# Moving a wait on small loads behind the cross attention, and reordering the first ten microseconds, in a decoder layer on eight cores

## The chip, the cores and the metric

The kernel runs on all eight cores of one Trainium2 chip. Each core works on two of the sixteen samples and no core talks to another. The metric is device time in microseconds (us) of the slowest core. Inside a core five engines run side by side, each through its own list of instructions in order: TensorE (PE, with its weight loads as PEld), VectorE (DVE), ScalarE (ACT), GpSimd (POOL) and SyncE (SP, which here only issues transfers). They meet through semaphores.

## The reference

For each sample of 128 rows by 256 columns, in float32:

```
x = x + self_attention(layernorm(x))              # 16 heads of 16, causal softmax
x = x + cross_attention(layernorm(x), ctx)        # 16 heads of 16, no mask, biases
y = layernorm(x)
for l in (0, 1):
    h = shift_token(y)                            # half of the columns from the row above
    q, k, v = split(h @ wqkv[l])                  # 8 heads of 64
    q, k = l2norm(q) * q_scale[l], l2norm(k) * k_scale[l]
    q, k = rotary(q, k)                           # position factors cos, sin, scale
    y = y + local_attention(q, k, v) @ wo[l]
    h = layernorm(shift_token(y)) * ln_g + ln_b
    y = y + (a * gelu(g)) @ w2[l] + b2[l]         # a, g = split(h @ w1[l] + b1[l])
out = x + y
```

## The kernel before

Both samples of a core go through the same list of some 235 steps, `STEPS`. A second tuple, `TURNS`, says how many steps each sample takes in turn: the first number is for sample 0, the next for sample 1, and so on. `both_samples` merges the two lists by it, and each engine walks the merged list and runs those steps that are its own. So `TURNS` counts steps of every engine, and where one step is moved in `STEPS`, each step between its old and its new place changes its number in the list by one, and may then stand on the other side of a step of the other sample.

A step is written here with its sample in front and its phase and part behind: "0: scores 1 0" is sample 0, phase 1 (cross attention), quad 0. The attention phases are 0 (self), 1 (cross), 2 and 3 (local). In phases 0 and 1 the sixteen heads go in four quads. A quad passes through these steps:

- `scores` on PE (`wide_scores`, L357; in phase 0 a mask is added by a matmul first, L364) into one of two PSUM banks. From the third quad on it waits until the exponentials two quads back have read the bank: `pe.wait_ge(m.s_probs_ready, i - 1)` for j >= 2.
- `maximum` on DVE (L571), `exponentials` on ACT (four ACTIVATE and four reads of the accumulator, L742), `row sums` on DVE (a reciprocal, L589), `normalise probabilities` on POOL (L812).
- `transposes` on PE (L385), `read transposes` on DVE (L598), `attend` on PE (L401).

In phase 1 `cross projection` (PE, L300) and `cross queries` (DVE, two instructions, L562) stand ahead of the quads. `output projection` (PE, L424) and `add` follow them.

The start: DVE clears a tile `warm`. PE runs `WARMING` = 5 matmuls on it (L491, 128x256, float32), which have no use but to be work, and then waits for the identity matrix. SP issues all loads: x of both samples, the identity, the self-attention weights in two parts (L243, L244), the contexts and the rest. DVE takes statistics of x (L514, L516), POOL turns the variance into 1/sigma in `deviations` (L805, L807), DVE normalises (L534), PE transposes (L293), ACT copies the transposed rows out (L707), and PE projects queries and keys (`project self`, L300, 8 matmuls for each sample; the profile shows two instructions for each matmul in float32) and values (L307). POOL also clears `V`, `Vc` and a column of `xL` for each sample (`clear`, L817 to L819).

The rotary factors: step `rotary factors` of sample 0 waits on POOL for all small loads, `pool.wait_ge(ld_small, 16 * SMALL_LOADS)`, and multiplies the position table by the scales of both layers, 12 small instructions (L844, L846). They are first read in the first local layer, after the cross attention.

Of the kernel before, what the change touches and what calls it, by code (L numbers as in the profile page):

```python
# [21 lines left out]
ACT = mybir.ActivationFunctionType  # L22
# [3 lines left out]
P = 128  # L26
SAMPLES = 16
NS = SAMPLES // CORES
D = 256
# [32 lines left out]
ADD_LOCAL = (ADD_LOCAL0, ADD_LOCAL1)  # L62


WARMING = 5

STEPS = """
    statistics 0, deviations 0, normalise 0, clear, transpose rows 0, read rows 0, project self, self queries,  # L70
    project self values, self keys 0, self values, transpose context, self keys 1, scores 0 0, read context,
    rotary factors, scores 0 1, maximum 0 0, exponentials 0 0, scores 0 2, maximum 0 1, row sums 0 0,
    exponentials 0 1, normalise probabilities 0 0, transposes 0 0, maximum 0 2, row sums 0 1,
    normalise probabilities 0 1, scores 0 3, read transposes 0 0, exponentials 0 2, maximum 0 3, row sums 0 2,
    transposes 0 1, normalise probabilities 0 2, exponentials 0 3, context key projection, read transposes 0 1,
# [5 lines left out]
    transposes 1 0, exponentials 1 1, scores 1 3, row sums 1 1, normalise probabilities 1 1, read transposes 1 0,  # L81
    transposes 1 1, maximum 1 3, exponentials 1 2, row sums 1 2, attend 1 0, normalise probabilities 1 2,
    read transposes 1 1, exponentials 1 3, transposes 1 2, row sums 1 3, attend 1 1, read transposes 1 2, attend 1 2,
    normalise probabilities 1 3, add bias 0, transposes 1 3, read transposes 1 3, attend 1 3, read outputs 1,
    output projection 1, add 1, statistics 2, deviations 2, normalise 2, transpose rows 2, read rows 2,
    project keys 0, project queries 0, key squares 0, query squares 0, key sums 0, rotate keys 0, key norms 0,
    rotate queries 0, add keys 0, query sums 0, add queries 0, normalise keys 0, query norms 0, transpose queries 0,
# [42 lines left out]
def build_program(shapes):  # L130
    nc = bass.Bass("TRN2", target_bir_lowering=False)
    a = {k: nc.dram_tensor("in_" + k, shape, F32, kind="ExternalInput").ap() for k, shape in shapes.items()}
    out = nc.dram_tensor("out_0", (NS, P, D), F32, kind="ExternalOutput").ap()
    with ExitStack() as ctx:
        decoder(nc, ctx, a, out)
    return nc
# [9 lines left out]
def decoder(nc, ctx, a, out):  # L146
    def sb(name, shape, dtype=F32):
        return ctx.enter_context(nc.sbuf_tensor(name, shape, dtype))

    def sem(name):  # L150
        return ctx.enter_context(nc.semaphore(name))


    w_self = sb("w_self", [P, KT, 3 * D])
# [21 lines left out]
    own = sb("own", [P, QUAD])  # L176
    minus_half = sb("minus_half", [P, 2 * HEADS])

    warm = sb("warm", [P, 2 * P])
    warm_set = sem("warm_set")  # L180

    ld_ident, ld_mask, ld_self, ld_self_v, ld_self_out, ld_cross, ld_cross_out, ld_small = (
        sem(n) for n in ("ld_ident", "ld_mask", "ld_self", "ld_self_v", "ld_self_out", "ld_cross", "ld_cross_out", "ld_small"))
# [52 lines left out]
    with nc.Block() as block:  # L236
        @block.sync
        def _(sp):
# [1 line left out]
            sp.dma_start(samples[0].X[:], a["x"][0]).then_inc(samples[0].s_x_in, 16)  # L240
            sp.dma_start(samples[1].X[:], a["x"][1]).then_inc(samples[1].s_x_in, 16)
            sp.dma_start(ident[:], a["c_ident"]).then_inc(ld_ident, 16)
            sp.dma_start(w_self[:, :, 0:2 * D], a["w_self"][:, :, 0:2 * D]).then_inc(ld_self, 16)  # L243
            sp.dma_start(w_self[:, :, 2 * D:], a["w_self"][:, :, 2 * D:]).then_inc(ld_self_v, 16)  # L244
            for m in samples:
                sp.dma_start(m.C[:], a["ctx"][m.s]).then_inc(m.s_c_in, 16)
            sp.dma_start(own[:], a["c_own"]).then_inc(ld_mask, 16)
# [29 lines left out]
        def _(pe):  # L277
# [211 lines left out]
            pe.wait_ge(warm_set, 1)  # L489
            for _ in range(WARMING):  # L490
                pe.matmul(samples[0].T[:, 0:2 * P], warm[:, 0:P], warm[:], start=True, stop=True)  # L491
# [203 lines left out]

        @block.scalar
        def _(act):
            def read_context(m):
                act.wait_ge(m.s_c_bank, 1)
                act.copy(m.cT[:].rearrange("p t c -> p (t c)"), m.O[:, 0:D]).then_inc(m.s_cT_ready, 1)  # L700
# [81 lines left out]
            def gates(m, l, f):  # L782
# [6 lines left out]
                if FT * l + f >= 2:  # L789
                    act.wait_ge(m.s_hid_ready, FT * l + f - 1)  # L790
                act.activation(m.gate[f % 2][0:nf, :], bank[rows, at:at + P], ACT.Gelu,  # L791
                               bias=b_1[rows, l, 1, f:f + 1]).then_inc(m.s_gate_ready, 1)

            follow({"read context": read_context, "read rows": read_rows, "self queries": self_queries,
                    "self values": self_values, "context values": context_values, "exponentials": exponentials,
                    "read transposes": read_pT, "read outputs": read_outputs, "key squares": key_squares,
# [161 lines left out]
```

## Time and profile before

| what | us |
|---|---|
| median of three runs | 183.94 |
| lowest and highest | 183.80, 184.71 |
| span of the profiled execution, slowest core (core 2) | 185.8 |
| span of the fastest core in it (core 7) | 173.9 |
| busy in the slowest core: PE, DVE, ACT, POOL | 161.6, 92.5, 73.9, 65.8 |

No time of its own, beside the span, is given for the profiled execution; the span of its slowest core stands for it. It is 1.9 us, or 1.0%, above the median of the runs. The page describes core 2. The same execution can be read for the other seven cores too.

### The profile page before, as it was taken

What the parts mean: (1) busy time and instruction counts of PE and PEld (TensorE: products, weight loads), DVE (VectorE), ACT (ScalarE), POOL (GpSimd) and SP (SyncE); (2) the same over time, 40 slices, a digit from 0 to 9 for tenths busy, and PEclk for the clock granted to TensorE, in tenths of its full rate; (3) what the DMA queues carried; (4) which work ended last, traced back from release to release, by engine and by line L of the source; (5) the groups of instructions that cost most, each with busy time, mean ns of one, the idle gap of its engine ahead of it and who ended that gap; (6) DMA issues with size and microseconds to landing.
All of it is one profiled execution on the core that took longest, in us unless ns stands there. A gap on an engine that the chain in (4) does not pass through costs nothing.

```text
span 185.8 us, 3244 instructions; the slowest of 8 cores (173.9 to 185.8 us)
## 1 busy us (share of the span) xinstructions
PE 161.6 (87%) x878; PEld 110.0 (59%) x878; DVE 92.5 (50%) x217; ACT 73.9 (40%) x274; POOL 65.8 (35%) x95
## 2 busy tenths in 40 slices
PE   6469992999979999887997979999989879899994
PEld 5269321368655445553563757897654457778972
DVE  3504451435663586636995423634585952247430
ACT  0032680633114497003328762532421959415410
POOL 1600009443030267414887141400446492334000
PEclk9957997558996699979999999999999999999999
DMA  3888799999400000000000000000000000000001
GB/s 70 255 245 131 134 280 322 335 313 332 153 10 0 0 2 5 0 0 0 0 0 0 4 0 2 4 2 0 0 0 4 0 0 2 0 0 4 2 4 56
DMA packets 6449, 12.39 MB, mean 67 GB/s; under 512 B 1740, under 2 KB 5024, under 8 KB 5920
## 3 DMA queue, kind: packets, MB, share of 16 engines
q1 hardware_dynamic: 6432, 12.19, 22.4%
q8 instruction: 8, 0.13, 0.3%
q14 instruction: 9, 0.07, 0.1%
HBM read 11.92 MB, written 0.26 MB: 66 GB/s over the span
## 4 chain that ended last, share of the span: by engine, by line
PE 55%; DVE 11%; issue 8%; SPq 7%; DMA 6%; POOL 6%; ACT 4%; DVEq 1%; ACTq 0%; POOLq 0%
PE scores L476 7%; PE transposes L424 7%; PE transposes L385 7%; DMA b<-in_b 6%; PE outputs L484 6%; PE scores L307 6%; PE scores L357 5%; PE outputs L401 4%; PE scores L375 3%; PE scores L300 2%; PE transposes L476 2%; POOL probs L812 2%; PE outputs L411 2%; DVE wide L637 2%; ACT probs L742 1%
## 5 line engine op out<-in xcount | busy, mean ns | idle before, releaser
L812 POOL TENSOR_TENSOR probs<-probs,rec 128x512 f32<-128x512 f32 x24 | 25.2, 1060 | 31.7 <-DVE rec L589 31.6
L742 ACT ACTIVATE probs<-scores,negmax 128x128 f32<-128x128 f32 x64 | 22.5, 394 | 17.2 <-PE transposes L385 11.8
L571 DVE TENSOR_REDUCE negmax<-scores 128x4 f32<-128x512 f32 x24 | 16.4, 688 | 18.6 <-PE scores L357 13.1
L385 PE MATMUL transposes<-ident,probs 128*128 128x128 f32 x96 | 16.8, 308 | 5.4 <-POOL probs L812 5.0
L357 PE MATMUL scores<-wide,qT 64*128 64x512 f32 x32 | 20.1, 817 | 0.4 <-DVE qT L562 0.2
L385 PEld LDWEIGHTS transposes<-ident,probs 128*128 128x128 f32 x96 | 11.7, 156 | 14.2 <-issue 13.8
L476 PE MATMUL scores<-hT,w 128*128 128x128 f32 x128 | 16.6, 277 | 0.7 <-DVE hid L680 0.7
L307 PE MATMUL scores<-w_qkv,xL 128*128 128x512 f32 x32 | 15.9, 631 | 0.9 <-ACT xL L710 0.9
L476 PEld LDWEIGHTS scores<-hT,w 128*128 128x128 f32 x128 | 15.5, 192 | 1.6 <-issue 1.5
L598 DVE COPY pT<-transposes 128x512 f32<-128x512 f32 x16 | 10.8, 686 | 8.8 <-PE transposes L385 8.6
L742 ACT ACTIVATE probs<-scores,negmax,rn 128x128 f32<-128x128 f32 x32 | 14.2, 461 | 2.0 <-DVE negmax L581 2.0
L742 ACT ACTIVATION_READ_ACCUMULATOR probs<-scores,negmax 128x1 f32 x64 | 14.9, 234 | 0.0
L856 POOL TENSOR_TENSOR rn<-ss,minus_half 128x8 f32<-128x8 f32 x8 | 13.4, 1670 | 1.2
L805 POOL TENSOR_SCALAR vare<-mv 128x1 f32<-128x1 f32 x10 | 2.2, 224 | 29.2 <-DVE mv L516 29.2
L484 PE MATMUL outputs<-w,hid 128*128 128x256 f32 (+1 forms) x48 | 11.9, 389 | 0.1
L766 ACT ACTIVATE sq<-scores 128x512 f32<-128x512 f32 x8 | 4.8, 597 | 15.8 <-PE scores L307 15.8
L307 PEld LDWEIGHTS scores<-w_qkv,xL 128*128 128x128 f32 x32 | 6.2, 207 | 6.8 <-issue 6.5
L484 PEld LDWEIGHTS outputs<-w,hid 128*128 128x128 f32 (+1 forms) x48 | 8.5, 189 | 2.6 <-issue 1.8
L375 PEld LDWEIGHTS scores<-kTl,qTl 64*128 64x128 f32 x64 | 7.7, 187 | 2.9 <-issue 2.9
L357 PEld LDWEIGHTS scores<-wide,qT 64*128 64x128 f32 x32 | 5.8, 233 | 5.9 <-issue 5.9
L375 PE MATMUL scores<-kTl,qTl 64*128 64x128 f32 x64 | 9.2, 285 | 0.0
L791 ACT ACTIVATE gate<-scores,b 128x128 f32<-128x128 f32 x16 | 5.7, 366 | 8.6 <-DVE hid L680 4.5
(105 smaller groups left out, 271.5 us busy)
## 6 DMA issues: line engine op xcount, KB each, us to landing
w_qkv<-in_w_qkv SPq DMA_DIRECT2D x2, 1536.0 KB, 18.4
w<-in_w SPq DMA_DIRECT2D x2, 1386.0 KB, 20.8
w<-in_w SPq DMA_DIRECT2D x2, 640.0 KB
wo_loc<-in_wo_loc SPq DMA_DIRECT2D x2, 512.0 KB, 18.4
w_cross<-in_w_cross SPq DMA_DIRECT2D x1, 768.0 KB, 6.3
w_self<-in_w_self SPq DMA_DIRECT2D x1, 512.0 KB, 5.2
X<-in_x SPq DMA_DIRECT2D x2, 128.0 KB, 2.1
w_self<-in_w_self SPq DMA_DIRECT2D x1, 256.0 KB, 5.2
```

The source lines that it names most:

```text
L307: last = pe.matmul(bank[:, at:at + width], xT[:, k, :], w[:, k, lo:lo + width], start=k == 0, stop=k == KT - 1)
L357: pe.matmul(m.S[i % 2][:], m.qT[rows, t, :], keys[rows, t].rearrange("p h c -> p (h c)"), start=phase == CROSS, stop=True).then_inc(m.s_sc ...
L375: last = pe.matmul(m.S[i % 2][:, t * P:(t + 1) * P], m.qTl[rows, t, :], m.kTl[rows, t, :], start=False, stop=t == IT - 1)
L385: last = pe.transpose(m.T[:, h * P:(h + 1) * P], m.probs[i % 2][:, h, :], ident[:])
L424: last = pe.matmul(m.T[:, 0:D], m.oT[:, t, :], w[:, t, :], start=t == 0, stop=t == tiles - 1)
L476: last = pe.matmul(bank[0:n, at:at + P], w_1[l][:, k, col:col + n], m.hT[:, k, :], start=k == 0, stop=k == KT - 1)
L484: last = pe.matmul(m.O[:, 0:D], m.hid[f][0:nf, :], w_2[l][0:nf, f, :], start=f == 0, stop=f == FT - 1)
L571: dve.tensor_reduce(m.negmax[i % 2][:], m.S[i % 2][:].rearrange("p (h c) -> p h c", h=QUAD), AX.X, ALU.max, negate=True).then_inc(m.s_negm ...
L598: dve.tensor_copy(m.pT[i % 2][:].rearrange("p h c -> p (h c)"), m.T[:]).then_inc(m.s_pT_ready, 1)
L742: last = act.activation(m.probs[i % 2][:, h, :], m.S[i % 2][:, h * P:(h + 1) * P], ACT.Exp, scale=scale, bias=m.negmax[i % 2][:, h:h + 1], ...
L812: pool.tensor_tensor(m.probs[i % 2][:], m.probs[i % 2][:], m.rec[i % 2][:].unsqueeze(2).broadcast_to([P, QUAD, P]), ALU.mult).then_inc(m.s ...
L856: pool.tensor_tensor(rn, ss, minus_half[:, 0:HEADS], ALU.pow).then_inc(m.s_rn_ready, 1)
```

## The change

```
-WARMING = 5
+WARMING = 12

 STEPS = """
-    statistics 0, deviations 0, normalise 0, clear, transpose rows 0, ...
+    clear, statistics 0, deviations 0, normalise 0, transpose rows 0, ...
...
-    rotary factors, scores 0 1, maximum 0 0, exponentials 0 0, ...
+    scores 0 1, maximum 0 0, exponentials 0 0, ...
...
-    normalise probabilities 1 3, add bias 0, transposes 1 3, ...
+    normalise probabilities 1 3, add bias 0, rotary factors, transposes 1 3, ...

+    table = sb("table", [P, 1])

             sp.dma_start(ident[:], a["c_ident"]).then_inc(ld_ident, 16)
-            sp.dma_start(w_self[:, :, 0:2 * D], a["w_self"][:, :, 0:2 * D]).then_inc(ld_self, 16)
-            sp.dma_start(w_self[:, :, 2 * D:], a["w_self"][:, :, 2 * D:]).then_inc(ld_self_v, 16)

         @block.scalar
         def _(act):
+            act.dma_start(w_self[:, :, 0:2 * D], a["w_self"][:, :, 0:2 * D]).then_inc(ld_self, 16)
+            act.dma_start(w_self[:, :, 2 * D:], a["w_self"][:, :, 2 * D:]).then_inc(ld_self_v, 16)
+            act.wait_ge(warm_set, 1)
+            act.activation(table[:], warm[:, 0:1], ACT.Exp)
```

Five edits: seven more warm-up matmuls; the clears are the first step; the rotary factors go from place 16 of the list to place 92, behind `add bias 0`; the two loads of the self-attention weights are issued by ACT instead of SP; and ACT runs one exponential of one column before its first copy. `TURNS` is unchanged. Worked out from the two lists, the order on the engines changes in these places (what is not named keeps its order):

```
start    POOL  before: 0 deviations, 1 deviations, 0 clear, 1 clear
               after:  0 clear, 1 clear, 1 deviations, 0 deviations
         DVE   before: 1 normalise, 0 normalise      after: 0 normalise, 1 normalise
phase 0  PE    1 transposes 0 1 goes ahead of 0 attend 0 0; 0 attend 0 2 ahead of 1 transposes 0 2;
               1 attend 0 3 ahead of 0 output projection 0
         DVE   0 maximum 0 3 ahead of 1 read transposes 0 0; two pairs of row sums change places
         POOL  1 normalise probabilities 0 1 ahead of 0 normalise probabilities 0 1
phase 1  DVE   1 cross queries ahead of 0 maximum 1 0; 0 maximum 1 2 ahead of 1 maximum 1 0;
               1 maximum 1 2 ahead of 0 maximum 1 3
         ACT   1 exponentials 1 0 ahead of 0 exponentials 1 1
         PE    1 transposes 1 1 ahead of 0 attend 1 1
         POOL  0 add bias 0, rotary factors, 1 normalise probabilities 1 2
```

From phase 2 on the orders are the same.

## Rows read from the trace of the kernel before

**Rows 1.** Spans and granted clock of the cores; the page's clock row.

```profile
core 2: 185.8 us, clock 0.917
core 7: 173.9 us, clock 0.980
...
PEclk9957997558996699979999999999999999999999
```

**Rows 2.** Timeline of core 2, first stage: start, length, engine, line, what.

```profile
1.61 4.50 PE L491 MATMUL transposes<-warm 128*128 128x256 f32 x10 [1.61 <-DVE warm L688]
5.98 0.52 POOL L817 MEMSET V<- 128x512 f32 x1
6.14 2.28 DVE L534 TENSOR_SCALAR xn<-X,mv,rstd 128x256 f32<-128x256 f32 x2 [1.50 <-POOL rstd L807]
8.57 0.63 PE L293 MATMUL transposes<-ident,xn 128*128 128x128 f32 x4 [2.46 <-DVE xn L534]
9.07 1.28 ACT L707 ACT_TABLE_LOAD   x1 [9.07 <-PE transposes L293]
10.36 0.65 ACT L707 COPY xT<-transposes 128x256 f32<-128x256 f32 x2
10.88 5.41 PE L300 MATMUL scores<-xT,w_self 128*128 128x128 f32 x24 [1.68 <-ACT xT L707]
17.02 1.89 PE L307 MATMUL transposes<-w_self,xT 128*128 128x256 f32 x8
```

**Rows 3.** Timeline of core 2, around the rotary factors.

```profile
24.14 0.17 DVE L589 RECIPROCAL rec<-rsum 128x4 f32<-128x4 f32 x1
27.43 0.32 POOL L844 TENSOR_TENSOR rots<-rot,qks 128x64 f32<-128x64 f32 x1 [19.47 <-DMA b<-in_b]
30.20 4.03 POOL L812 TENSOR_TENSOR probs<-probs,rec 128x512 f32<-128x512 f32 x4
31.39 2.09 PE L385 MATMUL transposes<-ident,probs 128*128 128x128 f32 x8 [3.84 <-POOL probs L812]
54.49 1.13 PE L300 MATMUL scores<-xT,w_cross 128*128 128x128 f32 x8 [0.71 <-ACT xT L707]
```

**Rows 4.** Timeline of core 7, self attention.

```profile
17.98 1.89 PE L307 MATMUL transposes<-w_self,xT 128*128 128x256 f32 x8
28.43 1.35 PE L385 MATMUL transposes<-ident,probs 128*128 128x128 f32 x8
44.49 0.40 DVE L534 TENSOR_SCALAR xn<-X,mv,rstd 128x256 f32<-128x256 f32 x1
46.17 1.13 PE L300 MATMUL scores<-xT,w_cross 128*128 128x128 f32 x8 [0.71 <-ACT xT L707]
```

**Rows 5.** Timeline of core 7, start of the cross attention.

```profile
50.44 0.37 ACT L742 ACTIVATE probs<-scores,negmax 128x128 f32<-128x128 f32 x1 [1.60 <-DVE negmax L571]
50.56 0.61 DVE L562 TENSOR_SCALAR qT<-scores,b_cols 128x128 f32<-128x128 f32 x2 [0.33 <-PE scores L300]
51.68 0.69 DVE L571 TENSOR_REDUCE negmax<-scores 128x4 f32<-128x512 f32 x1 [0.51 <-PE scores L357]
51.73 0.21 ACT L742 ACTIVATION_READ_ACCUMULATOR probs<-scores,negmax 128x1 f32 x1
52.58 0.37 ACT L742 ACTIVATE probs<-scores,negmax 128x128 f32<-128x128 f32 x1 [0.63 <-DVE rec L589]
53.96 0.38 ACT L742 ACTIVATE probs<-scores,negmax 128x128 f32<-128x128 f32 x1
54.34 1.12 PE L357 MATMUL scores<-wide,qT 64*128 64x512 f32 x2
```

**Rows 6.** Timeline of core 7, end of the cross attention.

```profile
61.17 0.72 POOL L826 TENSOR_TENSOR XB<-X,b_o 128x256 f32<-128x256 f32 x1
61.85 1.04 POOL L812 TENSOR_TENSOR probs<-probs,rec 128x512 f32<-128x512 f32 x1
64.13 0.63 PE L385 MATMUL transposes<-ident,probs 128*128 128x128 f32 x4
```

More of the change, by code:

```diff
@@ L62 @@
 ADD_LOCAL = (ADD_LOCAL0, ADD_LOCAL1)
-WARMING = 5
+WARMING = 12
 STEPS = """
-    statistics 0, deviations 0, normalise 0, clear, transpose rows 0, read rows 0, project self, self queries,
+    clear, statistics 0, deviations 0, normalise 0, transpose rows 0, read rows 0, project self, self queries,
     project self values, self keys 0, self values, transpose context, self keys 1, scores 0 0, read context,
-    rotary factors, scores 0 1, maximum 0 0, exponentials 0 0, scores 0 2, maximum 0 1, row sums 0 0,
+    scores 0 1, maximum 0 0, exponentials 0 0, scores 0 2, maximum 0 1, row sums 0 0,
     exponentials 0 1, normalise probabilities 0 0, transposes 0 0, maximum 0 2, row sums 0 1,
@@ L83 @@
     read transposes 1 1, exponentials 1 3, transposes 1 2, row sums 1 3, attend 1 1, read transposes 1 2, attend 1 2,
-    normalise probabilities 1 3, add bias 0, transposes 1 3, read transposes 1 3, attend 1 3, read outputs 1,
+    normalise probabilities 1 3, add bias 0, rotary factors, transposes 1 3, read transposes 1 3, attend 1 3, read outputs 1,
     output projection 1, add 1, statistics 2, deviations 2, normalise 2, transpose rows 2, read rows 2,
```

## The prediction

> **What bounds the kernel now.** I read the cores first, then the clock, then the timeline. The spans of one execution differ by 11.9 us, 185.8 on core 2 and 173.9 on core 7, and the spans go with the mean clock, 0.917 against 0.980 [rows 1]. The eight cores run one program, so two of them compared show what a late transfer and a low clock cost. The clock row has three low places: slices 3 and 4 of the 40 (each 4.65 us), 7 to 10, then 13 and 14 with a short one at 18 [rows 1].
>
> The first is the self projection. PE warms up until 6.11, waits for the normalised rows, transposes at 8.57 and waits again for the table load and the copy; then 24 projection instructions take 5.41 us, 0.225 each [rows 2]. The second is the rotary factors. On core 2 the first reciprocal is there at 24.3, but POOL sits in front of `rotary factors` until the last small load lands, at 27.43, runs its 12 instructions and comes to the first `normalise probabilities` at 30.20; PE stands idle for 3.84 us before its transposes, and the eight of them then take 2.09 us where core 7 takes 1.35 [rows 3, 4]. On core 7 the loads land earlier, and PE reaches these transposes at 28.43 with no wait: from the end of the projection on it is PE's own work that sets the time there [rows 4]. How much the wait costs: the second cross projection block of both cores is compared. Core 2 starts its values 0.96 us before core 7 (17.02 against 17.98) and its cross projection 8.32 us behind it (54.49 against 46.17), so wait and slow clock cost 9.3 us on core 2 [rows 2 to 4]. The rest of the 11.9, 3.6 us, is what the two later low stretches cost core 2 [rows 1].
>
> **The base.** Without rotary factors in the self attention every core should look like core 7 there, so I build on core 7 and 173.9. On it removing them gives nothing, since PE never waited.
>
> **The first stage.** Warm-up: 24 instructions. Ten took 4.50 us, 0.45 each; the same shape costs 1.89 / 8 = 0.236 in the values at 17.02 [rows 2]. The warm-up is thus at the lower level (1.2 GHz), though the clock row reads full there, and the transposes at 8.57, 0.157 each, are fast. The clock rose between 6.11 and 8.57. If it rises at 6.11, 14 fast ones end the warm-up at 9.4; if at 8.57, it ends at 10.5; if never, at 12.4. I take 9.9. Everything else that the transposes need is there before: `xn` came at 8.42 and was held up, one pair taking 2.28 us while POOL cleared tiles from 5.98, where one takes 0.40 elsewhere [rows 2, 4]; with the clears in front both are ready at about 7. The weights now start beside x instead of behind x and the identity, and may push x back; the warm-up hides up to some 2.9 us of that (7 to 9.9). SP's later loads all move up by two issues, and once the rotary factors stand later nobody waits for them. The table load, 1.28 us at 9.07 [rows 2], moves under the warm-up. So: transposes at 9.9, the copy 0.50 later (8.57 to 9.07), projection 0.52 behind that (10.36 to 10.88), at 10.9 [rows 2]. Its 32 instructions at the full clock cost between 0.225 / 2 = 0.113 and 1.13 / 8 = 0.141 each [rows 2, 4]; I take 0.122, so 3.9 us. It ends at 14.8, against 17.98 on core 7: **-3.2** (bounds -0.5 with the whole warm-up slow, -4.1).
>
> The load alone is seen here as 1.28 us with the copy right behind it. The Trainium skill ("ScalarE: Activation LUTs", What ACT_TABLE_LOAD costs) gives the same load and some 1.4 us of drain beside it; by that the edit would give 2.7, but the trace shows no such gap, and the sum stays as it is either way, since the warm-up ends last.
>
> **Order in the self attention.** "1 attend 0 3" ahead of "0 output projection 0" makes sample 0 wait for a copy of transposes; half of it comes back at the layernorm. An estimate: **+0.4** (0 to 0.9).
>
> **Order in the cross attention.** This is the term that speaks against the change. On core 7 `cross queries` of sample 1 ends at 51.17 [rows 5]. DVE used to do "0 maximum 1 0" before it, and ACT started the exponentials at 50.44. Now that maximum is behind it: 51.17 + 0.69 = 51.86, exponentials at 52.07, 1.50 long (50.44 to 51.94), until 53.57. "0 scores 1 2" waits for them and takes 1.1: 54.8. DVE then has "0 maximum 1 2" ahead of "1 maximum 1 0": 2 x 0.69, 56.3. ACT has the exponentials of sample 1 ahead of "0 exponentials 1 1": 0.2 and 2 x 1.38 (52.58 to 53.96), until 59.2. Only then may PE start "0 scores 1 3", which ran at 54.34 [rows 5]: 5.0 us later, with PE idle for about 2.8. Two score blocks to 61.5, the maxima of 1 and then 0 to 62.9, exponentials of "0 1 3" to 64.5, of "1 1 2" to 65.9. POOL gets the row sums of "0 1 2" behind the second maximum, three quads at 1.04 to 66.3 and the bias, 0.7, to 67.0; "1 normalise probabilities 1 2" would be at 67.0 to 68.0, its transposes at 68.2, against 61.85 and 64.13 [rows 6]: +4.1. And there stand the rotary factors, 30.20 - 27.43 = 2.77 us [rows 3], with rec for "1 1 2" already there: nothing hides them, because `0 output projection 1` is queued behind these transposes on PE. Together **+6.8** (2 where the new order costs nothing and POOL's slack of 1.1 takes a part, 7.6 with everything serial). PE waits another 2.8 there.
>
> **The clock after these waits.** Two waits of 2.8 us; after 3.84 us of it the clock of core 2 fell [rows 1, 3]. Prices: two low stretches for 3.6 together in these later stages, and 9.3 - 3.8 = 5.5 for the one behind the rotary wait, where PE had work all through. Mine lie in the later stages, behind longer waits: **+4.2** for both (0 if none falls, 11 if both are of the dear kind).
>
> The Trainium skill ("TensorE: Matmul & The Clock Gate", HAM oscillation) says that a wait between bursts of matmuls lets the clock fall, and the next burst starts slow. Core 2 agrees for the wait of 3.84. By it the warm-up helps and the new cross order hurts; with no fall the sum would be 4.2 less.
>
> **Sum.** 173.9 - 3.2 + 0.4 + 6.8 + 4.2 = 182.1 as a span of the slowest core. The profiled span was 1.0% over the median of the runs, 185.8 to 183.94; so 182.1 x 0.99 = 180.3, -2.0%. All cores should now lie close together.
>
> **Rivals.**
> - *The new cross order is nearly free*, and the stage is PE's: then 173.9 - 3.2 + 0.4 + 2 (rotary) + 1.8 (one low stretch) = 174.9, times 0.99 is 173. For it: PE is busy on core 7 in most of that stage. Against it: the waits above are all written in the code. 22 in 100.
> - *Slower*: the clears now start at about 1.2, as DVE clears `warm`. If POOL's clears hold DVE as they held `xn` (about 1.9 us too long), `warm` is set at 3.4, the warm-up starts and ends 1.9 later, and if the clock doesn't rise in it the projection runs slow as well, 32 x 0.225 = 7.2 instead of 3.9 (+3.3). 182.1 + 1.9 + 3.3 = 187.3, times 0.99 is 185.4. It decides where both together pass 4.7, so only with the slow projection and 1.4 us of delay. For it: `xn` [rows 2]. Against it: DVE's clear is over when PE starts at 1.61 [rows 2], so it begins no later than POOL's. 13 in 100.
> - *The stall isn't gone*: another load comes late where the small loads did, and the fast self attention of core 7 is not reached. Then 9.3 comes back on some core less the 2.8 that POOL no longer does, and the cross terms are partly hidden in it: 183 to 185. No wait for a load on core 7 speaks for it. 8 in 100.
> - My forecast, 177 to 184: 57 in 100.
>
> **How the numbers follow.** A difference under 0.5% (183.0 to 184.9) is what a measurement can't tell from none. Faster by more: the order rival's 22, nearly all of the forecast, 51, and 1 of the others: 0.74. Same: 6 of mine, 6 of the stall: 0.12. Slower: 0.14. The range goes from 172.5 (most of the cheap order) to 185 (leaves the slower rival out).
>
> **What would show each step.** The transposes at 9.4 to 10.5 and a full clock in the projection; POOL's clears over before the statistics; `xn` at 0.4 each. No idle time on PE between the projection and the output projection of the self attention, on any core. In the cross attention a wait of PE for the exponentials of 2 to 3 us before "0 scores 1 3", another for POOL behind the rotary factors, and a low clock after them. I am wrong if PE is busy there, or if the warm-up starts at 3.4.

## The result: 1.0% slower, where 2.0% faster was forecast

| | before | after |
|---|---|---|
| median of the runs beside each other (21 each) | 187.35 | 186.6 |
| lowest and highest | 183.74, 199.35 | 185.75, 204.14 |
| time after / time before, 95% interval | | 1.0103 [1.0054, 1.0151] |

The ratio leaves out the runs that lie over 1.5% above the fastest of their kernel, 13 of before's 21 and 6 of the changed kernel's, which is why it doesn't follow from the two medians. A second set of runs (c1 below) gave 1.0059 [0.9976, 1.0142], an interval that holds no change. So the changed kernel is about 1% slower by the ratio, and within 0.5% of before by the medians of all runs; the forecast was 180.3 us.

The cores of the changed kernel in its profiled execution (span, granted clock), three of the eight. It was a run of 190.85 us, longer than the median because of core 2:

```profile
core 0: 183.0 us, clock 0.970
core 2: 189.3 us, clock 0.937
core 5: 181.7 us, clock 0.981
```

Seven cores lie between 181.0 and 184.5; those of before lay between 173.9 and 185.8 [rows 1]. The fast core is gone, and the slow ones did not become fast. Core 2 is apart because of a low place late in the span, slices 32 to 34 of its clock row (4.7 us each):

```profile
PEclk9987999999978798799999999999999856999999
```

The low place at slices 7 to 10 of before [rows 1], behind the wait for the small loads, is gone. Slices 3 and 4, the self projection, are low as before, and 12 to 14 and 16 to 17 are the cross attention and what follows it.

**By stage.** The marks are instructions of PE: the first `transposes<-w_self` of the self values (end of the first stage), the `scores<-xT,w_cross` of the cross projection, and the output projection of sample 0 in the cross attention. Each entry is the time between two marks.

| us | start to values | self attention | cross attention | rest |
|---|---|---|---|---|
| before, cores 1, 2, 5, 6 | 16.1 to 17.2 | 37.2 to 37.6 | 19.1 (core 2: 21.4) | 108.6 (core 2: 109.9) |
| before, cores 0, 3 | 17.6, 17.5 | 34.0, 34.5 | 19.1 | 108.7 |
| before, cores 4, 7 | 17.45, 17.98 | 29.3, 28.2 | 19.08 | 108.65 |
| after, all but core 2 | 14.7 to 18.0 | 29.2 | 26.7 to 27.9 | 110.0 to 110.2 (core 5: 108.6) |
| after, core 2 | 17.6 | 29.2 | 27.9 | 114.6 |

On a slow core the change takes 8.0 to 8.4 us from the self attention and gives some 7.9 back in the cross attention and 1.4 in the rest; the first stage gains nothing there. The first stage on core 5 of after, PE's timeline first:

```profile
1.61 7.39 PE L491 MATMUL transposes<-warm 128*128 128x256 f32 x24 [1.61 <-DVE warm L688]
10.99 0.73 PE L293 MATMUL transposes<-ident,xn 128*128 128x128 f32 x4 [1.99 <-DVE xn L534]
12.01 5.44 PE L300 MATMUL scores<-xT,w_self 128*128 128x128 f32 x32 [0.29 <-ACT xT L712]
17.29 1.89 PE L307 MATMUL transposes<-w_self,xT 128*128 128x256 f32 x8
```

ACT's load of the table, and DVE's part:

```profile
2.45 1.28 ACT L701 ACT_TABLE_LOAD   x1 [2.45 <-DVE warm L688]
4.12 0.43 DVE L514 BATCH_NORM_STATS2 bn<-X 128x6 f32<-128x256 f32 x1 [2.65 <-DMA X<-in_x]
7.58 0.43 DVE L514 BATCH_NORM_STATS2 bn<-X 128x6 f32<-128x256 f32 x1 [2.75 <-DMA X<-in_x]
10.43 0.74 DVE L534 TENSOR_SCALAR xn<-X,mv,rstd 128x256 f32<-128x256 f32 x2 [2.13 <-POOL rstd L812]
```

The table load, at 9.07 on the path before [rows 2], is at 2.45 beside it. The two `xn` take 0.74 instead of 2.28. The warm-up ends at 9.0. But `xn` starts at 10.43, because the rows of sample 1 land late: their statistics start only at 7.58. PE waits 1.99, and the projection takes 0.170 an instruction: a lower clock for most of it. So it is on six of the eight cores; on cores 3 and 4 the 32 instructions take 3.81. A smaller part is an order that the early `clear` brought about: `xn` starts 2.85 us behind the second statistics here and 2.1 to 2.2 in the order of before (c3, and core 2 of before), because POOL now does the deviations of sample 1 ahead of those of sample 0, which `normalise` needs first. The page's DMA part (KB each, median us from issue to landing), before and then after:

```profile
X<-in_x SPq DMA_DIRECT2D x2, 128.0 KB, 2.1
```

```profile
X<-in_x SPq DMA_DIRECT2D x2, 128.0 KB, 4.3
w_self<-in_w_self ACTq DMA_DIRECT2D x1, 512.0 KB, 6.6
```

The cross attention on core 5 of after, PE:

```profile
46.47 1.13 PE L300 MATMUL scores<-xT,w_cross 128*128 128x128 f32 x8 [0.71 <-ACT xT L712]
50.69 2.14 PE L357 MATMUL scores<-wide,qT 64*128 64x512 f32 x4
53.93 1.13 PE L357 MATMUL scores<-wide,qT 64*128 64x512 f32 x4 [1.10 <-ACT probs L747]
...
59.74 1.84 PE L357 MATMUL scores<-wide,qT 64*128 64x512 f32 x4 [3.65 <-ACT probs L747]
...
70.99 0.63 PE L385 MATMUL transposes<-ident,probs 128*128 128x128 f32 x4 [1.22 <-POOL probs L817]
73.14 1.10 PE L424 MATMUL transposes<-wo_cross,oT 128*128 128x256 f32 x4 [0.96 <-DVE oT L606]
```

and what stands on DVE, ACT and POOL behind it:

```profile
50.87 0.61 DVE L562 TENSOR_SCALAR qT<-scores,b_cols 128x128 f32<-128x128 f32 x2 [2.54 <-PE scores L300]
51.39 1.28 DVE L571 TENSOR_REDUCE negmax<-scores 128x4 f32<-128x512 f32 x2
55.20 1.89 DVE L571 TENSOR_REDUCE negmax<-scores 128x4 f32<-128x512 f32 x3 [1.06 <-PE scores L357]
```

```profile
56.69 0.37 ACT L747 ACTIVATE probs<-scores,negmax 128x128 f32<-128x128 f32 x1 [2.90 <-DVE negmax L571]
```

```profile
66.33 0.72 POOL L831 TENSOR_TENSOR XB<-X,b_o 128x256 f32<-128x256 f32 x1
67.01 0.32 POOL L849 TENSOR_TENSOR rots<-rot,qks 128x64 f32<-128x64 f32 x1
...
69.80 2.04 POOL L817 TENSOR_TENSOR probs<-probs,rec 128x512 f32<-128x512 f32 x2
```

The first exponential of the stage stood at 50.44 on core 7 [rows 5]; here it follows the maximum behind `cross queries`. "0 scores 1 3", at 54.34 in [rows 5], runs at 59.74 after a PE wait of 3.65 us, and the factors hold POOL from 67.01 to 69.80, 2.79 us. PE waits 1.22 behind them.

### The profile page after: what moved, and what is told of

It reads as the page before. It is cut to its first block, busy times and chain, and to the rows that moved or that the text cites. A ratio compares the mean times of both kernels' runs of the same rounds, so it can differ in the third digit from the quotient of the medians.

```text
span 189.3 us, 3274 instructions; the slowest of 8 cores (181.0 to 189.3 us)
## 1 busy us (share of the span) xinstructions
PE 162.5 (86%) x892; PEld 111.8 (59%) x892; DVE 90.8 (48%) x217; ACT 74.2 (39%) x275; POOL 65.9 (35%) x95
## 4 chain that ended last, share of the span: by engine, by line
PE 58%; DVE 13%; issue 10%; POOL 8%; ACT 5%; DMA 3%; DVEq 1%; SPq 0%; POOLq 0%; ACTq 0%
PE scores L357 7%; PE scores L476 7%; PE transposes L424 6%; PE outputs L484 6%; PE scores L300 5%; PE transposes L385 5%; PE scores L375 4%; PE scores L307 4%; DMA X<-in_x 3%; POOL probs L817 3%; PE outputs L401 3%; PE outputs L411 2%; ACT probs L747 2%; PE scores L364 2%; PE transposes L476 2%
## 5 line engine op out<-in xcount | busy, mean ns | idle before, releaser
L747 ACT ACTIVATE probs<-scores,negmax 128x128 f32<-128x128 f32 x64 | 22.5, 384 | 11.4 <-DVE negmax L571 7.3
L571 DVE TENSOR_REDUCE negmax<-scores 128x4 f32<-128x512 f32 x24 | 16.2, 688 | 17.3 <-PE scores L357 9.2
L357 PE MATMUL scores<-wide,qT 64*128 64x512 f32 x32 | 17.6, 761 | 5.3 <-ACT probs L747 4.7
L385 PEld LDWEIGHTS transposes<-ident,probs 128*128 128x128 f32 x96 | 11.2, 151 | 12.4 <-issue 12.1
L307 PE MATMUL scores<-w_qkv,xL 128*128 128x512 f32 x32 | 14.9, 598 | 0.9 <-ACT xL L715 0.9
L747 ACT ACTIVATE probs<-scores,negmax,rn 128x128 f32<-128x128 f32 x32 | 14.3, 463 | 2.4 <-DVE negmax L581 2.4
L747 ACT ACTIVATION_READ_ACCUMULATOR probs<-scores,negmax 128x1 f32 x64 | 14.2, 223 | 0.0
L598 DVE COPY pT<-transposes 128x512 f32<-128x512 f32 x16 | 10.9, 685 | 6.0 <-PE transposes L385 5.9
L375 PEld LDWEIGHTS scores<-kTl,qTl 64*128 64x128 f32 x64 | 9.3, 222 | 3.4 <-issue 3.4
L375 PE MATMUL scores<-kTl,qTl 64*128 64x128 f32 x64 | 11.1, 323 | 0.0
L589 DVE RECIPROCAL rec<-rsum 128x4 f32<-128x4 f32 x24 | 4.0, 172 | 13.7 <-ACT probs L747 13.5
L357 PEld LDWEIGHTS scores<-wide,qT 64*128 64x128 f32 x32 | 4.7, 215 | 9.7 <-issue 9.6
L771 ACT ACTIVATE sq<-scores 128x512 f32<-128x512 f32 x8 | 4.8, 597 | 14.4 <-PE scores L307 14.4
L307 PEld LDWEIGHTS scores<-w_qkv,xL 128*128 128x128 f32 x32 | 5.7, 190 | 6.1 <-issue 5.9
```

The source lines that it names most:

```text
L307: last = pe.matmul(bank[:, at:at + width], xT[:, k, :], w[:, k, lo:lo + width], start=k == 0, stop=k == KT - 1)
L357: pe.matmul(m.S[i % 2][:], m.qT[rows, t, :], keys[rows, t].rearrange("p h c -> p (h c)"), start=phase == CROSS, stop=True).then_inc(m.s_sc ...
L375: last = pe.matmul(m.S[i % 2][:, t * P:(t + 1) * P], m.qTl[rows, t, :], m.kTl[rows, t, :], start=False, stop=t == IT - 1)
L385: last = pe.transpose(m.T[:, h * P:(h + 1) * P], m.probs[i % 2][:, h, :], ident[:])
L571: dve.tensor_reduce(m.negmax[i % 2][:], m.S[i % 2][:].rearrange("p (h c) -> p h c", h=QUAD), AX.X, ALU.max, negate=True).then_inc(m.s_negm ...
L598: dve.tensor_copy(m.pT[i % 2][:].rearrange("p h c -> p (h c)"), m.T[:]).then_inc(m.s_pT_ready, 1)
```

## The experiments

Ratios are against the kernel before on the same chip. Where none stands, the two medians are given. In a list, `spare` is a step that no engine runs; it keeps the places of the others, so that a planned order isn't moved by the edit.

### a1, a2, a3, a4: four edits on the changed kernel, one chip

**a1: the weights back on SP's queue.**

```diff
+            sp.dma_start(w_self[:, :, 0:2 * D], ...).then_inc(ld_self, 16)      # behind ident
+            sp.dma_start(w_self[:, :, 2 * D:], ...).then_inc(ld_self_v, 16)
-            act.dma_start(w_self[:, :, 0:2 * D], ...)
-            act.dma_start(w_self[:, :, 2 * D:], ...)
```

> The changed kernel with the two loads of the self-attention weights issued by SP again, behind x and the identity. Theory 1 (x of sample 1 shares the transfer engines with the weights and lands some 4 us late, so PE waits about 2 us after the warm-up and the projection runs at the low clock): the second statistics start at 3.9 to 5.1 instead of 7.1 to 8.3, the transposes at 9.0 to 9.5 with no wait of PE before them, the 32 projection instructions take about 3.8 us on all cores, the values start near 14.0 instead of 14.7 to 18.0 (most at 17.2), and the time falls by 2.5 to 3.5 us, to 183 to 184. Rival (the front is covered by something later): the values start earlier and the time stays within 0.5 us.

199.89 (199.5 to 201.08), 1.068 [1.058, 1.078]. The first stage did what it should, 13.3 to 14.3 us, self attention 29.2 and cross attention 27.8 to 29.1. But the rest took 125.4 us. Two windows of core 0 (stretch, length, busy time of PE, PEld, DVE, ACT and POOL with their instructions, granted clock, DMA share, GB/s):

```profile
42.00:55.00 13.00, 8.53 (x32) 4.34 (x32) 5.60 (x12) 4.27 (x23) 1.83 (x3) 0.81 0.51 183
55.00:170.00 115.00, 104.74 (x508) 70.24 (x508) 55.81 (x134) 46.79 (x162) 48.36 (x63) 0.78 0.00 1
```

From some 42 us to the end the clock reads 0.81, less where a low stretch is in the window. That is a value between the two levels, and the rest takes 125.4 us where the changed kernel takes 110.05, 1.14 times as long. The expectation of 183 to 184 us missed by 16, and nothing in it had this clock. It is taken up below (d1, d2).

**a2: the old order of the lists, the factors at their new place.**

```diff
-    rotary factors, ...            (old place, dropped by the change)
+    spare, ...
-    ... add bias 0, rotary factors, transposes 1 3
+    ... add bias 0, transposes 1 3
             # POOL, add_bias, behind xb_ready
+            rotary_factors(m)
```

> The changed kernel with an empty step in the rotary factors' old place, and the factors computed inside the step add bias 0, so that the places of all steps between and the order of PE, DVE, ACT and POOL are those of before, and POOL still runs the factors between add bias 0 and normalise probabilities 1 1 2. Theory 1 (the order of the cross attention costs 4.1 us and the waits in it bring low clock): the wait of PE before scores 1 3 of sample 0, 3.65 us on core 5, is gone, the wait of 1.2 us for the quad behind the factors stays, and the time falls by 4 to 6.5 us, to 180 to 182. Rival (order free, the loss is all in the front or in POOL's 2.8 us): within 1 us of the changed kernel, 185 to 187.

181.2 (180.49 to 181.38), 0.9675 [0.9616, 0.9734]. Self attention 27.93 on all cores, cross attention 20.76 (core 5: 21.65), rest 108.6 to 110 (core 5: 115.2, one more low stretch). The two kernels differ in the order of the other steps alone, and so the order that the planner makes of the moved step is all that separates 3.3% faster from 1% slower. PE at the end of the cross attention on core 0:

```profile
45.02 1.13 PE L300 MATMUL scores<-xT,w_cross 128*128 128x128 f32 x8 [0.71 <-ACT xT L712]
...
64.64 0.63 PE L385 MATMUL transposes<-ident,probs 128*128 128x128 f32 x4 [1.74 <-POOL probs L817]
65.77 1.13 PE L424 MATMUL transposes<-wo_cross,oT 128*128 128x256 f32 x4
```

The wait of 1.74 for POOL is what the factors cost there: 20.76 us for the stage against 19.08.

**a3: as a2, but the factors behind POOL's last quad of the self attention.**

```diff
     # POOL, normalise_probs, after its quad
+    if m.s == 1 and i == QUADS[SELF] - 1:
+        rotary_factors(samples[0])
```

> As the kernel with the old order, but POOL runs the rotary factors right behind normalise probabilities 0 3 of sample 1, where POOL sat idle for 4.7 us before deviations 1 (core 7 of the kernel before), later than the last small load lands. Theory 1 (the 2.8 us of the factors lie on the path behind add bias 0 and on none here): 2.8 us less than the kernel with the old order, and another 0 to 1.5 for low clock that no longer follows, 176 to 179. Rival (POOL's slack of 1.1 us and PE's other waits hide most of them): 0 to 1.5 us less.

178.05 (176.07 to 178.8), 0.9488 [0.9395, 0.9582]. Self attention 27.95, cross attention 19.08 to 19.23. There POOL has nothing to do, and the 2.8 us are hidden.

**a4: a3 with the weights on SP (the edit of a1).**

> As the kernel with the factors in POOL's idle time, and with the weights' loads on SP as well. Theory 1 (the three costs add up): 2.5 to 3.5 us less than with the weights on ACT's queue, 173 to 176, and every core close to the others, at the low clock nowhere but by chance. Rival (with the order repaired the front's gain is lost in the attention that follows): within 1 us of the kernel with the factors in the gap.

175.06 (four of five runs 175.05 to 175.2, one 171.71) beside 187.66 of before. The profile is of the run of 171.71: all eight spans lie within 168.7 to 170.2, clock full. In each of the other four one or two cores read 0.97 and take 173.5 to 173.7. First stage 12.95 to 14.5 where a3 had 14.4 to 18.0. PE of core 5:

```profile
9.30 3.81 PE L302 MATMUL scores<-xT,w_self 128*128 128x128 f32 x32 [0.39 <-ACT xT L712]
12.95 1.89 PE L309 MATMUL transposes<-w_self,xT 128*128 128x256 f32 x8
```

32 instructions at 0.119 each, and starting 2.7 us earlier than on core 5 of after. This edit brings no 0.81 here, in none of the five runs.

### b1, b2, b3, b4: the parts by themselves

**b1: the changed kernel with the factors at their old place.**

```diff
-    scores 0 1, maximum 0 0, ...
+    rotary factors, scores 0 1, maximum 0 0, ...
-    add bias 0, rotary factors, transposes 1 3
+    add bias 0, transposes 1 3
```

> The changed kernel with the rotary factors back in their old place: only the edits of the start are left (12 warm-up matmuls, clears first, weights on ACT's queue, early exponential). Theory 1 (the late x of sample 1 eats what the warm-up and the early table load give): the values start where they did, 17 to 18, and the time is that of the kernel before within 1 us; the wait for the small loads and the low clock behind it are there as before. Rival (the start is worth 2 to 3 us on its own and the moved factors lose more than all of it): 2 us or more below the kernel before.

191.26 (185.49 to 192.98) beside 186.59, where within 1 us was expected. Self attention 29.1 on the best core and 37.0 to 44.8 on four. When the last of the small loads lands differs from core to core. POOL on core 0, then PE:

```profile
33.67 0.32 POOL L849 TENSOR_TENSOR rots<-rot,qks 128x64 f32<-128x64 f32 x1 [23.77 <-DMA b<-in_b]
```

```profile
37.63 2.09 PE L385 MATMUL transposes<-ident,probs 128*128 128x128 f32 x8 [11.84 <-POOL probs L817]
```

So the other four edits don't remove the wait; moving the factors does. That they lengthen it is suggested by this profile (33.67 against 27.43 in [rows 3]) and not shown: the runs of the two kernels overlap. PE stood for 11.84 us, and the eight transposes behind took 2.09, as in [rows 3].

**b2: the kernel before with the factors moved in the list, and nothing else.**

```diff
-    rotary factors, scores 0 1, ...
+    scores 0 1, ...
-    add bias 0, transposes 1 3
+    add bias 0, rotary factors, transposes 1 3
```

> The kernel before with only the rotary factors' step moved behind add bias 0 (and the places of the steps between shifted by one, as in the changed kernel). Theory 1: all of the change's loss lies here: the self attention gets faster by up to 9 us on the slowest core, the cross attention slower by 6.5 to 7 us and by what low clock follows, so 1.5 to 3 us above the kernel before, like the changed kernel. Rival (the loss is in the start): 2 us or more below the kernel before.

202.15 (201.02 to 202.96) beside 186.59. Cores 0, 1, 6 and 7: self attention 29.2, cross attention 26.9 to 27.9, spans 182.7 to 185.6, as in the changed kernel. Cores 2 to 5: 0.81 and spans of 198 to 199. The order, then, comes from this one move, and the move alone is enough for the 0.81. The expectation had 1.5 to 3 us above before; it was 15.6.

**b3: the kernel before with the factors in POOL's gap (the edit of a3).**

> The kernel before with only the rotary factors taken out of their place (an empty step stays there, so every order is that of before) and run by POOL behind normalise probabilities 0 3 of sample 1. Theory 1 (what the move was meant to give): every core becomes like core 7 of the kernel before, 173.9 to 176 of span, 175.5 to 178 of time, 6 to 8 us below the kernel before. Rival (another wait, for other loads, takes the place of the one removed): less than 3 us below.

176.24 (175.52 to 179.6), 0.9459 [0.9388, 0.9531], spans 172.0 to 174.7, all cores with 27.93 in the self attention and 19.09 in the cross. POOL on core 4, around the new place:

```profile
38.11 1.04 POOL L812 TENSOR_TENSOR probs<-probs,rec 128x512 f32<-128x512 f32 x1 [1.15 <-DVE rec L589]
39.10 0.32 POOL L846 TENSOR_TENSOR rots<-rot,qks 128x64 f32<-128x64 f32 x1
...
43.82 0.22 POOL L805 TENSOR_SCALAR vare<-mv 128x1 f32<-128x1 f32 x1 [1.88 <-DVE mv L516]
```

The factors end near 41.9 and POOL then waits 1.88 us: the gap is 4.7 us wide and 2.8 of it is used.

**b4: a1 once more.**

> The same kernel as a1_weights_sp, once more, since its granted clock read 0.81 on all eight cores from 41 us to the end, which no other kernel here showed. Theory 1 (a disturbance of the chip that has nothing to do with the change): this time 183 to 184, with the clock at full or half. Rival (this start together with this cross attention brings the 0.81 about): 199 to 201 again.

199.43 (197.63 to 205.72), 1.0725 [1.0615, 1.0834]. So a1 was no passing disturbance. Both are recorded for one chip; the 0.81 came on another too, in c1, c4, d1 and d2.

### c1, c2, c3, c4: the changed kernel again, and refinements, another chip

**c1: the changed kernel itself.**

> The changed kernel itself, on the same chip as the three kernels below. Both theories: within 1.5% of the kernel before, slowest core some 184 to 185 of span, the wait of 3 to 4 us before scores 1 3 of sample 0 on every core.

189.0, median of 10 (185.62 to 203.7), before 188.01; 1.0059 [0.9976, 1.0142]. Spans 181.6 to 184.1. Four of the ten runs lie at 202 to 204, with 0.81 on two or four cores, so this kernel too has it in some runs.

**c2: a4 with the old number of warm-up passes.**

```diff
-WARMING = 12
+WARMING = 5
```

> As a4_gap_sp, but with 5 warm-up matmuls instead of 12. Theory 1 (the longer warm-up carries the clock into the projection): the transposes start near 7.5 to 8.5 instead of 9.0 to 9.9, then the projection runs at the low clock on most cores, its 32 instructions in 5.5 to 6.5 us instead of 3.8; the values start 1 to 1.5 us later and the time is 1 to 2 us above a4_gap_sp. Rival (the warm-up only delays the transposes): values earlier and the time 0.5 to 1 us below a4_gap_sp.

175.1 (173.22 to 176.7), 0.9344 [0.9238, 0.9451]. PE on core 1:

```profile
1.60 4.60 PE L493 MATMUL transposes<-warm 128*128 128x256 f32 x10 [1.60 <-DVE warm L690]
7.36 1.09 PE L295 MATMUL transposes<-ident,xn 128*128 128x128 f32 x4 [1.16 <-DVE xn L536]
8.97 6.18 PE L302 MATMUL scores<-xT,w_self 128*128 128x128 f32 x32 [0.52 <-DMA w_self<-in_w_self]
```

It starts the projection earlier than a4 and ends it later, since it takes 6.18 instead of 3.81. The values begin at 13.45 to 16.3 instead of 12.95 to 14.5: up to 1.8 us later. The time doesn't show it: 175.1 is a4's 175.06, where 1 to 2 us more were expected.

**c3: a4 with the clears ahead of the list, so that the order of the layernorm steps is also the old one.**

```diff
-    clear, statistics 0, deviations 0, normalise 0, transpose rows 0, ...
+    statistics 0, deviations 0, normalise 0, spare, transpose rows 0, ...
             # POOL, before its steps
+            for m in samples:
+                clear(m)
```

> As a4_gap_sp, with the clears run ahead of the list (an empty step stands in their old place), so that deviations and normalisation of the first layernorm have the order of before. Theory 1 (with x on time the warm-up ends last, not the layernorm): the same time as a4_gap_sp within 0.5 us. Rival (deviations of sample 1 ahead of those of sample 0 delay the start): the values start up to 1 us earlier and the time falls by as much.

173.52 (171.24 to 175.11), 0.9248 [0.9134, 0.9363]: the lowest ratio of all. First stage 12.9 to 14.0. In the profiled run of 171.24 the spread between cores is gone, as in a4's of 171.71:

```profile
core 1: 168.5 us, clock 0.999
...
core 7: 169.7 us, clock 1.000
```

That c3 is better than a4 is not shown. The runs of both lie near 171.5 or near 175.1 (c3: two, one at 173.52 and two; a4: one and four), and in both the warm-up ends last in the first stage. Nor do the intervals of c3 and c2 lie apart.

**c4: the changed kernel with three of its swapped steps put back by hand.**

```diff
+    ahead((0, "maximum", 1, 0), (1, "cross queries"))
+    ahead((1, "maximum", 1, 0), (0, "maximum", 1, 2))
+    ahead((0, "exponentials", 1, 1), (1, "exponentials", 1, 0))
```

> The changed kernel with three steps of the cross attention put back: on DVE maximum 1 0 of sample 0 ahead of cross queries of sample 1, and maximum 1 0 of sample 1 ahead of maximum 1 2 of sample 0; on ACT exponentials 1 1 of sample 0 ahead of exponentials 1 0 of sample 1. Everything else, the rotary factors' place too, is the changed kernel. Theory 1 (these three make the wait before scores 1 3): that wait falls from 3.65 us to under 0.5, scores 1 3 start 4.5 to 5 us earlier against the cross projection, and the time falls by 3.5 to 6 us, to 180 to 182. Rival (the other changes of order, in the self attention and on PE, make the loss): less than 1.5 us.

184.6 (182.51 to 197.4), 0.9892 [0.9793, 0.9991]. The cross attention falls from 26.93 to 22.05 (22.0 to 24.5 over the cores), so 4.9 us come from these three steps; of the other 2.97 over the old 19.08, a2 gives 1.7 to the factors, and 1.3 is left for the rest of the order. The rest of the kernel takes 111.7 instead of 110.05. PE of core 1:

```profile
44.76 1.13 PE L310 MATMUL scores<-xT,w_cross 128*128 128x128 f32 x8 [0.71 <-ACT xT L722]
...
64.66 0.90 PE L395 MATMUL transposes<-ident,probs 128*128 128x128 f32 x4 [1.95 <-POOL probs L827]
67.09 2.04 PE L434 MATMUL transposes<-wo_cross,oT 128*128 128x256 f32 x4 [0.52 <-DVE oT L616]
```

and two windows of core 1 (columns as in a1):

```profile
44.80:64.00 19.20, 15.87 (x98) 8.43 (x98) 11.50 (x28) 12.39 (x68) 10.48 (x21) 1.00 0.05 18
64.00:78.00 14.00, 11.56 (x45) 7.01 (x46) 4.89 (x13) 0.43 (x2) 3.20 (x6) 0.53 0.00 0
```

The cross attention now runs at the full clock, and the wait for POOL behind the factors, 1.95, is followed by 14 us at 0.53: the lower level (1.2 GHz). In after the clock was low behind both waits, in slices 12 to 14 and 16 to 17. So a third of what the three steps win, 1.65 us in the rest, is lost again behind the next wait, and the time is 184.6, where 180 to 182 was expected. In b1 and [rows 3] too the instructions behind the wait ran at the lower rate. The Trainium skill ("TensorE: Matmul & The Clock Gate", HAM oscillation) says that a wait between bursts of matmuls lets the clock fall, and that the next burst starts slow; these rows agree.

### d1, d2: where the 0.81 comes from

All kernels that showed it often have the new order of the self attention. d1 is c4 with the weights on SP. d2 is the changed kernel with the weights on SP, a `spare` between `context values` and `cross projection`, and the factors called inside `add bias 0`, which gives the old order from the cross attention on.

```diff
-    ..., context values, cross projection, ...
+    ..., context values, spare, cross projection, ...
```

> The kernel with the three steps of the cross attention put back, and the weights' loads on SP. Theory 1 (the costs add up): values start at 13 to 14.5 instead of 14.7 to 19, 2.5 to 4 us less than c4_three_steps, 179 to 182, and the clock reads full or half only. Rival (the early start in this list brings the clock of 0.81 from 41 us on, whatever the cross attention does): 195 or more, on all cores.

> The changed kernel with the weights on SP, the self attention in the changed kernel's order, and from the cross attention on the order of before (an empty step between the two), the rotary factors inside add bias 0. Theory 1: from the values to the cross projection 29.2 us, as in the changed kernel, against 27.9 in the old order, so 1.3 us; then a cross attention of 20.8 us instead of 26.9; the time is a4_gap_sp plus 1.3 and 1.7 and perhaps a low stretch, 175 to 178. Rival (the 0.81 goes with the self attention's new order): 190 or more.

d1: 194.16 (193.39 to 198.71). d2: 195.16 (194.94 to 195.52), beside 186.5. Neither comes out at the sum of its costs. Both are near what their rivals had, d1 just under it, and not on all cores: in both profiled runs cores 0 to 3 read 0.81 to the end and cores 4 to 7 don't. d1's windows, core 0 and then core 4, the columns as in a1:

```profile
20.00:40.00 20.00, 19.46 (x139) 11.77 (x138) 12.19 (x26) 10.82 (x58) 8.23 (x8) 1.00 0.92 288
90.00:160.00 70.00, 66.18 (x329) 47.61 (x329) 31.76 (x79) 32.22 (x100) 23.65 (x26) 0.81 0.00 1
```

```profile
20.00:40.00 20.00, 19.46 (x140) 12.25 (x140) 12.64 (x28) 9.85 (x54) 8.58 (x10) 1.00 0.95 289
90.00:160.00 70.00, 63.82 (x392) 48.57 (x392) 34.83 (x90) 33.16 (x92) 25.72 (x31) 1.00 0.00 1
```

Both dies (cores 0 to 3 and 4 to 7) have the same work and the same PE busy time until 40 us. On the other die d1 spans 173.8 to 176.1, with 22.05 in the cross attention (core 5: 22.5). d2's die took 177.2 to 179.2: the empty step at the junction brought a wait of PE of 1.8 us at the end of the self attention (30.6 to 30.8) and a low stretch behind it (24.5 to 25.3 in the cross attention), so d2 doesn't say what the cross order costs by itself.

Counted over all runs that list their clocks, by the queue of the self-attention weights and the order of the self attention:

| runs with 0.81 on some cores | new order in the self attention | old order |
|---|---|---|
| weights on SP | 29 of 29 (a1, b4, b2, d1, d2) | 0 of 58 (before 38; a4, b3, c2, c3) |
| weights on ACT | 7 of 36 (the changed kernel 2 of 21 and 4 of 10, c4 1 of 5) | 0 of 15 (a2, a3, b1) |

It is not the cross attention that brings it. In the profiled runs of the five kernels of the first field it starts, on 28 cores, from 2.5 us ahead of the first cross projection instruction to 0.2 behind it, at 41.2 to 45.5 us. No quad of the cross attention had run by then, and the factors come some 20 us later. On core 0 of d2, whose cross projection starts at 44.76 (columns as in a1):

```profile
40.00:42.00 2.00, 1.54 (x8) 1.01 (x6) 1.75 (x6) 0.00 (x0) 0.79 (x2) 1.00 1.01 324
42.00:44.00 2.00, 0.45 (x2) 0.21 (x2) 1.43 (x4) 0.71 (x3) 0.79 (x2) 0.82 0.84 224
```

What is left in common is the new order of the self attention. One rival stands. In the kernels of the field with 58 runs POOL runs the factors before 42 us, and in those of the field with 29 behind it. No run has the old order, the weights on SP and the late factors together; a2 has the old order and the late factors, but with the weights on ACT and in five runs only. Why the weights on SP make it certain, and what in the chip asks for it, is open.

## Why the prediction was wrong

**The base.** Held. Without the factors every core reaches 27.93 in the self attention in the old order (a2, a3, b3), as core 7's 28.2 said. The rival with a stall that isn't gone fell.

**The first stage, -3.2.** This step failed, and it is the largest miss among the terms. The full clock and a start of the projection at 10.9 were forecast; the start was 12.01 on core 5, the projection took 5.44 and not 3.9, and the values start at 17.3, 0.7 before core 7's of before. On core 7 they start at 17.96, where 14.8 was forecast: a gain of nothing instead of 3.2. Table load and clears went as described. The term that was mis-sized is that of the weights beside x: "the warm-up hides up to some 2.9 us of that". The statistics of sample 1 moved from between 3.9 and 5.1 to between 6.6 and 8.3 us, and `xn` stood at 9.5 to 11.1 and not at 7, some 0.7 of it by the new order of the deviations; the warm-up, ending at 8.6 to 9.8 and not 9.9, didn't cover it. Behind the wait the projection ran slow on six of the eight cores. (The 24 instructions in 5.41 us of [rows 2] are those inside the window that was read; all 32 take 6.30 on core 2. That touches only the price of a slow projection, 7.2 us in the slower rival.) With the weights on SP (a4) the values come at 12.95 to 14.5, which is the forecast's 14.8 or better.

**Order in the self attention, +0.4.** 29.2 against the 27.93 of a2, which has the old order: +1.27. Right in sign, three times too small.

**Order and factors in the cross attention, +6.8.** Measured +7.6 to 8.8 with what the clock takes inside the stage, +7.85 on core 0. "0 scores 1 3" was worked out for 59.35 on core 7's clock and ran at 59.74. The walk through the orders was right; of its parts the factors were 1.7 and not 2.8 (a2 against a3), which fits the 1.1 us of slack that POOL has there, and the order with its slow clock 6.2 and not 4.1 (4.9 of it in three steps). So the rival with a cheap order fell.

**The clock after these waits, +4.2.** Over-sized. After shows 1.4 to 1.6 in the rest, and a part of the 1.0 by which the cross attention is over the 6.8. The waits were where they should be (3.65 and 1.22 us on PE, where 2.8 and 2.8 were forecast).

**The sum and the factor 0.99.** The second failed step. In each of the 21 runs of the changed kernel the device time is the span of the slowest core plus 1.5 to 1.6 us, and in all the later runs plus 1.5 to 1.7. So the profiled execution of before, 185.8 us on core 2, was a run of about 187.35 us, and not the one of 183.94. The factor of 0.99 took it for the same. The sum 182.1 means 183.7 us and not 180.3. Against 183.94 that is no change, so the forecast of -2% came from this step. Against the 187.35 that the 21 runs of before gave later it would still have been -2%: the three first runs were low ones.

Core 7 can be set against the sum term by term, since the sum was built on it: 3.2 more in the first stage, 0.6 in the self attention (29.2 where 28.2 + 0.4 was forecast), 1.0 in the cross attention, 2.6 less in the rest. That is 182.1 + 2.2 = 184.3, its span. Of the 6.3 us between 180.3 and 186.6, then, 3.4 are the factor, 2.2 the terms, and 0.7 that some other core is a little slower still.

**The rivals.** The slower one had the right sign and the wrong mechanism. DVE's clear ends before PE starts at 1.61, and it doesn't wait for POOL; what goes wrong at the start is a late x. The side on which the result fell had 0.14. With 183.7 in the place of 180.3, beside a before of 183.94, the forecast itself would have stood for no change, and that is where the chances should have been laid. In the second set (c1) the changed kernel can't be told from before.

**What the change would have given.** The wait removed is worth 8.0 us (new order) to 9.7 us (old order) on slow cores. Where the factors are put is the rest: in POOL's gap after the self attention the kernel is 5.4% faster (b3), and with the longer warm-up, the early table load and clears, and the weights left on SP 7.5% (c3).

## What to carry to other kernels

A step moved in a list that a planner reads is two changes: the step, and the new order of everybody else; keep the old order with an empty step and measure the two apart. Put work that nobody waits for into the widest gap of its own engine (here POOL after the last quad, 4.7 us wide), not behind a short step of the same list. And before a span is set against a median of runs, find what lies between a span and its own run's time: here a constant of about 1.55 us, not a ratio.

## What the runs showed of the chip that was not expected

- A second queue slows the first from the start. With 512 KB and 256 KB of weights issued by ACT at 1.07 and 1.75 us, two loads of 128 KB on SP's queue went from 2.1 to 4.3 us (DMA part of the page). Together with the order of the deviations this lost 2.5 us on core 5 and 3.2 on core 7 of the 3.2 that were to be won. With the weights on SP again (a1) the median is 3.2 and the statistics of sample 1 start at 3.9 to 6.0.
- The granted clock has a third value, 0.81, that lasts from about 41 to 46 us to the end and costs 14 to 17 us. It came in 36 runs, each time on whole pairs of neighbouring cores (0 and 1, 2 and 3, 4 and 5, 6 and 7), never on one core of a pair. It came in all runs of some kernels and in none of others. PE's busy time ahead of it does not tell them apart: 19.46 of 20 us in d1 on both dies, and 19.80 in a4 (core 4, 20 to 40 us), which never showed it.
- During the warm-up the clock row reads full while an instruction of the same shape takes up to twice as long: 10 in 4.60 us in c2 (core 1) and 24 in 6.87 in a4 (core 5), 0.46 and 0.29 each, where the same shape took 0.236 in [rows 2]. So the clock rises inside the longer warm-up and not in the shorter one. The values start up to 1.8 us earlier by it; in the times of c2 and a4 it isn't seen.
- One wait of PE of 1.95 us was enough for a stretch at 0.53 (c4, core 1; right behind this wait the rate was low on three of its eight cores). But the length of a wait alone doesn't decide. All eight cores of a2 wait 1.74 to 1.76 us at the same place; on core 5 the transposes right behind it take 1.08 us, at the lower rate, and on the other seven 0.63.
